# Start of a one-core kernel of eight layers: loads on two queues, one semaphore per purpose, and the first block's values ahead of the constants

### Which function is being tuned?

```python
def block(x):                       # cut to what matters here
    x = x + gate(layernorm(x))      # stage 0: softmax over outer product of two projections
    x = x + top_half_mlp(layernorm(x))       # stage 1
    x = x + deformable_conv(layernorm(x))    # stage 2
    x = x + moe(...); x = x + attention(...); x = x + moe(...)   # stages 3, 4, 5
    x = x + conv3x3(layernorm(x), w / sigma)                     # stage 6
    x = x + moe(...)                                             # stage 7

def tensor_norm(K, a, b, c, num_iters=20):   # sigma, complex power iteration
    for i in range(num_iters):
        d = norm(einsum('oihw,o,i,h->w', K, a*, b*, c*)); c = norm(... 'oihw,o,i,w->h')
        b = norm(... 'oihw,o,h,w->i');                    a = norm(... 'oihw,i,h,w->o')
    d = norm(...); return abs(einsum('oihw,o,i,h,w->', K, a*, b*, c*, d*))
```

### Which lines change?

- The one semaphore `first_loaded` becomes six: one each for block 0, block 1, `Ko`, the start vectors (`sigma_loaded`), the gate weights (`gate_loaded`) and the biases (`bias_loaded`). Each engine waits for what it reads.
- SP issues block 0, `Ko`, half of the gate weights, block 1, the biases, then the rest. ACT issues the three start vectors and the other half of the gate weights, behind its table load.
- POOL makes `ident` first and raises `consts_ready` to 1. The zeros follow. Then `sigma_start`, `rstd` of block 0, the rest of the constants (`later_constants`, which raises `consts_ready` to 2), sigma's matrix, and `rstd` of block 1.
- DVE normalises block 0 first. `kernel_columns` (the copies to `Ki`) and `gate_weights` follow, then the split of block 0, the statistics of block 1, the derived constants (`constants`), and the values of block 1.
- PE turns block 0 ahead of sigma's first products, which go to bank 5, since bank 6 holds the turned block.
- In `gate_weights` the three casts go ahead of the three subtractions. The fill of `before` is 0.0 instead of -0.5; the instruction stays the same.

```diff
-        first_loaded = sem("first_loaded")
+        x0_loaded = sem("x0_loaded")
+        x1_loaded = sem("x1_loaded")
+        ko_loaded = sem("ko_loaded")
+        sigma_loaded = sem("sigma_loaded")
+        gate_loaded = sem("gate_loaded")
+        bias_loaded = sem("bias_loaded")
...
-        first_loads = [
+        gate_bias_loads = [
             (gbias[:, 0:1], bcast(a["L0_conv_b1"], P)), (gbias[:, 1:2], bcast(a["L0_conv_b2"], P)),
             (gbias[:, 2:3], bcast(a["L0_conv_b3"], P)), (gbias[:, 3:4], bcast(a["L0_ffn_br"], P)),
-            (Ko[:], a["L3_conv_w"].rearrange("o i h w -> o i (h w)")),
-            (va[:], a["u1"]), (vb[:], a["u2"]),
+        ]
+        sigma_loads = [
+            (vb[:], a["u2"]), (va[:], a["u1"]),
             (ubc[:].rearrange("p h r -> p (h r)"), bcast(a["u3"].rearrange("h r -> (h r)"), P)),
         ]
+        gate_loads = {}
...
-            for b in range(2):
-                sp.dma_start(X[:, NT * b:NT * b + NT, :], x_v[:, NT * b:NT * b + NT, :]).then_inc(first_loaded, 16)
-            for dst, src in first_loads:
-                sp.dma_start(dst, src).then_inc(first_loaded, 16)
+            sp.dma_start(X[:, 0:NT, :], x_v[:, 0:NT, :]).then_inc(x0_loaded, 16)
+            sp.dma_start(Ko[:], a["L3_conv_w"].rearrange("o i h w -> o i (h w)")).then_inc(ko_loaded, 16)
+            for dst, src in gate_loads[0]:
+                sp.dma_start(dst, src).then_inc(gate_loaded, 16)
+            sp.dma_start(X[:, NT:2 * NT, :], x_v[:, NT:2 * NT, :]).then_inc(x1_loaded, 16)
+            for dst, src in gate_bias_loads:
+                sp.dma_start(dst, src).then_inc(bias_loaded, 16)
             for b in range(2, NB):
...
-            pool.memset(OMK_cols[:].bitcast(F32), 0.0)
+            pool.memset(ident[:], 0.0)
+            pool.memset(ones[:], 1.0)
+            pool.memset(neghalf[:], -0.5)
+            pool.memset(half[:], 0.5)
+            link(pool.memset(minus1[:], -1.0))
+            link(pool.affine_select(out=ident[:], in_=ident[:], compare_op=ALU.not_equal, fill=1.0, base=0,
+                                    pattern=[[-1, P]], channel_multiplier=1))
+            pool.nop().then_inc(consts_ready, 1)
             pool.memset(omb[:], 0.0)
             pool.memset(b2b[:], 0.0)
             pool.memset(c6b[:], 0.0)
             pool.memset(W2[5][:], 0.0).then_inc(w2_zeroed, 1)
-            pool.memset(ones[:], 1.0)
-            pool.memset(neghalf[:], -0.5)
-            pool.memset(half[:], 0.5)
-            pool.memset(minus1[:], -1.0)
             pool.memset(euler[:], 2.718281828459045)
+            pool.memset(OMK_cols[:].bitcast(F32), 0.0)
...
+            def later_constants():
+                link(pool.memset(spread[:], 0.0))
+                link(pool.tensor_copy(identb[:], ident[:]))
+                link(pool.memset(before[:], 0.5))
+                link(pool.affine_select(out=before[:], in_=before[:], compare_op=ALU.is_gt, fill=0.0, base=0,
+                                        pattern=[[P, 2], [-1, PIX]], channel_multiplier=1))
...
+                pool.nop().then_inc(consts_ready, 1)
...
-            pool.wait_ge(first_loaded, 16 * (2 + len(first_loads)))
-            link(pool.tensor_scalar(vb[:, 1:2], vb[:, 1:2], -1.0, None, ALU.mult))
-            link(pool.tensor_copy(vc[:], ubc[:].rearrange("p h r -> p r h")))
-            pool.nop().then_inc(ch_req, 1)
-            pool.wait_ge(ch_act, 2)
-            link(pool.tensor_copy(Mm[:].rearrange("p r k -> p (r k)"), msum[:, 0:2 * TAPS]))
-            rewind()
+            def sigma_start():
+                pool.wait_ge(sigma_loaded, 16 * len(sigma_loads))
+                link(pool.tensor_scalar(vb[:, 1:2], vb[:, 1:2], -1.0, None, ALU.mult))
+                link(pool.tensor_copy(vc[:], ubc[:].rearrange("p h r -> p r h")))
+                pool.nop().then_inc(ch_req, 1)
+
+            def sigma_matrix():
+                pool.wait_ge(ch_act, 2)
+                link(pool.tensor_copy(Mm[:].rearrange("p r k -> p (r k)"), msum[:, 0:2 * TAPS]))
+                rewind()
...
+            sigma_start()
             prep(0, 0)
+            later_constants()
+            sigma_matrix()
...
-            act.wait_ge(first_loaded, 16 * (2 + len(first_loads)))
+            for dst, src in sigma_loads:
+                act.dma_start(dst, src).then_inc(sigma_loaded, 16)
+            for dst, src in gate_loads[C]:
+                act.dma_start(dst, src).then_inc(gate_loaded, 16)
+            prep(0, 0, 0)
+            act.wait_ge(ko_loaded, 16)
+            slot2(-1, bank[5])
+            act.wait_ge(ch_pe, 2)
+            act.activation(msum[:, 0:2 * TAPS], bank[5][:, 280:280 + 2 * TAPS], ACT.Copy).then_inc(ch_act, 1)
             act.activation(Ko_taps[:], Ko[:].rearrange("o i k -> o k i"), ACT.Copy).then_inc(set_act, 1)
-            slot2(-1, bank[6])
-            act.wait_ge(ch_pe, 2)
-            act.activation(msum[:, 0:2 * TAPS], bank[6][:, 280:280 + 2 * TAPS], ACT.Copy).then_inc(ch_act, 1)
-            prep(0, 0, 0)
             prep(1, 0, 1)
...
-            pe.wait_ge(consts_ready, 2)
-            pe.wait_ge(first_loaded, 16 * (2 + len(first_loads)))
+            pe.wait_ge(consts_ready, 1)
+            pe.wait_ge(ko_loaded, 16)
...
-            pe.wait_ge(set_vec, 1)
-            pe.wait_ge(ch_req, 1)
-            times(Ki, vb, bank[6])
-            pe.wait_ge(ch_act, 1)
-            contract(va, bank[6])
-            pe.wait_ge(set_act, 1)
-            pe.wait_ge(ch_act, 2)
+            def sigma_start():
+                pe.wait_ge(set_vec, 1)
+                pe.wait_ge(ch_req, 1)
+                times(Ki, vb, bank[5])
+                pe.wait_ge(ch_act, 1)
+                pe.wait_ge(sigma_loaded, 16 * len(sigma_loads))
+                contract(va, bank[5])
...
                 gate_rows(0)
+                pe.wait_ge(gate_loaded, 16 * (len(gate_loads[0]) + len(gate_loads[C])))
                 gate_cols(0)
                 prep(1, s, 1)
+                pe.wait_ge(set_act, 1)
+                pe.wait_ge(ch_act, 2)
...
             prep(0, 0, 0)
+            sigma_start()
...
+            def kernel_columns():
+                vec.wait_ge(set_pe, 1)
+                mark(vec.tensor_copy(Ki[:, 0:8, :].rearrange("i k o -> i (k o)"), bank[0][0:C, :]))
+                mark(vec.tensor_copy(Ki[:, 8, :], bank[1][0:C, 0:C]))
+                settle()
+                vec.nop().then_inc(set_vec, 1)
+
+            def gate_weights():
+                vec.wait_ge(gate_loaded, 16 * (len(gate_loads[0]) + len(gate_loads[C])))
+                for j, k in enumerate((0, 2, 3)):
+                    w = gcol[:, k:k + 1].to_broadcast([P, P])
+                    mark(vec.tensor_copy(rep_hi[:, j, :], w))
+                settle()
+                for j, k in enumerate((0, 2, 3)):
+                    w = gcol[:, k:k + 1].to_broadcast([P, P])
+                    mark(vec.tensor_tensor(rep_lo[:, j, :], w, rep_hi[:, j, :].bitcast(F32), ALU.subtract))
+                settle()
+
+            def constants():
+                vec.wait_ge(bias_loaded, 16 * len(gate_bias_loads))
+                vec.wait_ge(consts_ready, 2)
+                mark(vec.tensor_tensor(fold[:], ident[:, 0:C], ident[:, C:P], ALU.add))
...
+            vec.wait_ge(x0_loaded, 16)
             prep_stats(0, 0)
             prep_norm(0, 0, 0)
+            kernel_columns()
+            gate_weights()
...
+                    if s == 0:
+                        vec.wait_ge(x1_loaded, 16)
                     prep_stats(1, s)
+                    if s == 0:
+                        constants()
                     if s == 4:
```

More of the change, by code:

```diff
@@ L390, in metaformer @@
         for rows in (slice(0, C), slice(C, P)):
-            first_loads += [
+            gate_loads[rows.start] = [
                 (gcol[rows, 0:1], col(a["L0_conv_w1"])), (gcol[rows, 1:2], col(a["L0_conv_w2"])),
@@ L479, in _ @@
-            link(pool.affine_select(out=ident[:], in_=ident[:], compare_op=ALU.not_equal, fill=1.0, base=0,
-                                    pattern=[[-1, P]], channel_multiplier=1))
-            link(pool.tensor_copy(identb[:], ident[:]))
-            pool.memset(before[:], 0.5).then_inc(consts_ready, 1)
-            pool.wait_ge(consts_ready, 1)
-            link(pool.affine_select(out=before[:], in_=before[:], compare_op=ALU.is_gt, fill=-0.5, base=0,
-                                    pattern=[[P, 2], [-1, PIX]], channel_multiplier=1))
@@ L501, in _ @@
                     link(pool.affine_select(out=v, in_=v, compare_op=ALU.not_equal, fill=1.0,
[L502 removed]
+                                            base=-IMG * (PARTS + q), pattern=[[0, 8], [-1, IMG]],
                                             channel_multiplier=1))
[L504 to L507 removed]
@@ L508, in _ @@
-            pool.nop().then_inc(consts_ready, 1)
+                pool.nop().then_inc(consts_ready, 1)
             def add(out, x, y):
@@ L1671, in _ @@
             vec.sem_inc(s_ready, 3)
```

(12 more changed lines are left out.)

55 lines of the change are left out of this document (26 added, 29 removed).

### What did one profiled run look like?

How to read it: one execution, slowest core, us unless ns; L and a number is a source line. 1 busy time by engine, 2 the same in 40 slices (tenths; PEclk the granted TensorE clock), 3 DMA queues, 4 the chain that set the end, 5 groups by cost and what they waited for, 6 DMA issues and landing times.

```text
span 1115.5 us, 16688 instructions
## 1 busy us (share of the span) xinstructions
PE 922.0 (83%) x4266; PEld 549.5 (49%) x4266; DVE 682.1 (61%) x2383; ACT 507.4 (45%) x1030; POOL 440.7 (40%) x1234
## 2 busy tenths in 40 slices
PE   2766487758988899899999976889996768999998
PEld 1655365535554545455544444455654554444443
DVE  2887567546455654564488857687765545666642
ACT  1333244446445653564266644344442013666664
POOL 4665666621542436336544401156555322111100
PEclk9999966559889988999799988697877667999999
DMA  4600000000000000000000000000000000000000
GB/s 75 92 1 1 0 0 0 1 1 1 1 1 0 0 0 0 0 1 1 1 1 1 0 1 0 0 1 0 0 1 1 0 0 1 6 5 9 5 5 9
DMA packets 26352, 6.21 MB, mean 6 GB/s; under 512 B 24068, under 2 KB 26244, under 8 KB 26308
## 3 DMA queue, kind: packets, MB, share of 16 engines
q1 hardware_dynamic: 26308, 5.70, 3.0%
HBM read 4.65 MB, written 1.05 MB: 5 GB/s over the span
## 4 chain that ended last, share of the span: by engine, by line
PE 50%; DVE 13%; issue 8%; ACT 4%; POOL 3%; DVEq 1%; ACTq 0%; POOLq 0%; another core or an unknown queue 0%
PE banks L1465 9%; PE banks L1291 6%; PE banks L1175 6%; PE banks L1176 4%; PE banks L1482 3%; PE banks L1489 2%; PE banks L1106 2%; PE banks L1433 2%; DVE weighted L2014 2%; PE banks L1283 2%; DVE summed L2018 2%; DVE V L1740 2%; PE banks L1439 2%; PE banks L1246 1%; PE banks L1279 1%
## 5 line engine op out<-in xcount | busy, mean ns | idle before, releaser
L651 POOL TENSOR_TENSOR rstd<-vareps,neghalf 128x4 f32<-128x4 f32 x64 | 65.9, 1030 | 259.3 <-DVE vareps L1724 254.2
L979 ACT ACTIVATE scratch<-banks,b 128x512 f32<-128x512 f32 x224 | 143.3, 682 | 51.0 <-PE banks L1176 38.6
L1465 PE MATMUL banks<-scratch,W 128*64 128x512 f32 (+1 forms) x448 | 147.2, 642 | 1.4 <-DVE weighted L2014 1.0
L1909 DVE TENSOR_TENSOR scratch<-banks,XR 128x1024 f32<-128x1024 f32 x72 | 87.5, 1224 | 89.7 <-PE banks L1283 63.3
L1175 PE MATMUL banks<-VS,W_hi 128*128 128x512 f32 x240 | 115.2, 480 | 2.1 <-DVE X L2090 1.0
L1176 PE MATMUL banks<-VS,W_lo 128*128 128x512 f32 x240 | 101.4, 422 | 0.0
L2014 DVE SCALAR_TENSOR_TENSOR weighted<-banks,b,cwide 128x512 f32<-128x512 f32 x72 | 54.0, 751 | 70.0 <-PE banks L1465 68.0
L1740 DVE TENSOR_SCALAR V<-X,moments,rstd 128x64 f32 (+1 forms) x256 | 67.5, 328 | 40.6 <-POOL rstd L651 33.5
L1291 PE MATMUL banks<-scratch,region 128*64 128x256 f32 x576 | 88.3, 433 | 3.0 <-DVE scratch L1909 3.0
L990 ACT ACTIVATE cwide<-banks 128x512 f32<-128x512 f32 x96 | 57.5, 599 | 64.9 <-PE banks L1482 64.5
L1175 PEld LDWEIGHTS banks<-VS,W_hi 128*128 128x128 f32 x240 | 48.8, 203 | 50.3 <-issue 25.8
(11 more groups left out here) (290 smaller groups left out, 1997.8 us busy)
## 6 DMA issues: line engine op xcount, KB each, us to landing
W<-in_L_ffn_W SPq DMA_DIRECT2D x3, 512.0 KB
X<-in_x SPq DMA_DIRECT2D x8, 128.0 KB, 2.6
out<-X SPq DMA_DIRECT2D x8, 128.0 KB, 2.0
cwide<-in_L_ffn_W SPq DMA_DIRECT2D x2, 256.0 KB
KC<-in_L_conv_kernel SPq DMA_DIRECT2D x2, 144.0 KB
W<-in_L_ffn_W SPq DMA_DIRECT2D x1, 256.0 KB
cwide<-in_L_ffn_w SPq DMA_DIRECT2D x2, 128.0 KB
Ko<-in_L_conv_w SPq DMA_DIRECT2D x1, 144.0 KB, 3.8
```

The lines of the kernel that those rows point to most:

```text
L651: pool.tensor_tensor(rstd[:], vareps[:], neghalf[:], ALU.pow).then_inc(rstd_ready, 1)
L979: act.activation(hid[:, c % 4, :], bank[c % 2][:, :], ACT.Gelu, bias=b1[s][:, w:w + 1]).then_inc(h_ready, 1)
L1465: ins = pe.matmul(y, W2[s][:, w, :], hid[:, c % 4, :], start=opens, stop=closes, skip_group_check=True)
L1909: vec.tensor_tensor(S[:, k % 3], pair(p), xr, ALU.mult).then_inc(s_ready, 1)
```

### How long did it take before?

| | us |
|---|---|
| median of 3 runs | 1123.42 |
| the three runs | 1124.02, 1123.42, 1118.41 |
| the profiled execution | 1117.29 |
| its span, first to last instruction | 1115.5 |
| TensorE busy | 922.0 (83%) |
| VectorE busy | 682.1 (61%) |
| ScalarE busy | 507.4 (45%) |
| GpSimd busy | 440.7 (40%) |

### What was expected?

The launch was taken as bound by waits, first for the last gate-weight column; the new order's steps summed to `rowmax` at 19.0 instead of 30.08 us, 11 us less, from 1120.8 to 1109.8, taken as 1110 us; range 1103 to 1118.

### Faster or slower?

The edit saved 1.1% of the run time.

| | before | changed |
|---|---|---|
| median of 20 runs each, us | 1122.30 | 1109.57 |
| lowest and highest | 1110.00, 1130.32 | 1100.04, 1126.59 |
| profiled execution | 1117.29 | 1106.04 |
| its span | 1115.5 | 1103.9 |
| first `rowmax` (DVE) | 30.08 | 18.27 |

The ratio is 0.9888, with the interval 0.9864 to 0.9913: 1.1% faster. The medians lie 12.7 us apart, the spans 11.6 us, the starts of the first `rowmax` 11.8 us. In some executions of either kernel the granted clock is lower and the time longer; the ratios leave these out, the medians and extremes don't.

A forecast was written before the change was run, and what follows sets the result against it.

The forecast's parts named there:

- Sigma's vectors: Launch, ACT's queue: third DMA goes out near 3.2 us, lands 2.5 us later, at 5.7 us.
- the bad one: Launch, ACT's DMAs: at worst sigma's vectors land as late as before, 8.1 us, costing 2.4 us.
- the good one: Launch, POOL: at best its zeros decide, by 4.56 us, which gives back 1.1 us.
- step 3: Launch, DVE: `V` of block 0 takes 1.05 us, to 8.5 us; through block 1's statistics at about 12.8 us.
- The new wait: Launch: POOL's later constants take 8.5 us, to 15.9 us; DVE, idle from 12.8 us, waits for them before `constants`.
- Derived constants: Launch, DVE: `constants` take 1.9 us, `V` of block 1 1.05 us; `rowmax` near 19.0 us, second `rstd` near 17.3.
- This step: Launch, PE: projections ready at 17.6 us, 1.3 us ahead of DVE, so sigma behind block 0's turn costs nothing.
- The rival with late gate weights: Launch: ACT's DMAs come after SP's list, weights land near 12.9 us; costs little, within the partial gain's chance 0.12.
- The rest: Launch: earlier issue of six later `X` blocks and the weights, and the new fill of `before`, count nothing.
- The lock: Launch: DVE and POOL share ports under an exclusive lock; up to 2.5 us of the 11 lost, nothing taken.
- the slower rival: Launch: DVE holds up POOL's constants 4.6 times, 8.5 us becoming 39 us; time 1140 us, chance 0.03.
- Given back later: Later stages: TensorE's clock falls for longer, costing 11.7 us, the whole gain; time near 1121 us, chance 0.12.

The follow-up runs named there:

- the kernel of the swapped calls: Changed kernel with POOL's later constants put back ahead of the first `rstd`; 1117.36 us, ratio 0.9986.
- The doubled selects: Changed kernel with the nine selects of `spread` on POOL done twice, same result; 1115.06 us, ratio 0.9943.
- the repeated kernel: Changed kernel as it is, measured a second time for its spread; 1112.75 us, ratio 0.9899.
- the kernel with both moves: Changed kernel with `spread` selects and DVE's derived constants in stage 1, and stage 1's first `rstd` ahead of the front of sigma's iteration; 1108.10 us, ratio 0.9808.

### Why was the prediction right?

The forecast was 1110 us; the median is 1109.57. The mark was to fall by 11 us to 19.0 us; it fell by 11.8 to 18.27. That the launch is worth its time at the end held. That the number came within 0.5 us is luck: the kernel before was taken at 1120.8 us and its median over 20 is 1122.30, the gain was taken at 11 us and is 12.7, and the two misses cancel. Step by step:

1. **Sigma's vectors** were 0.6 us too late. The step put ACT's three DMAs behind its table load, which would end at 2.02 us. The rows have the first at 0.84 us, beside the load; the third goes at 2.08 us, not 3.2, and takes 2.9 us to land, not 2.5. The first `rstd` starts at 5.77 us, not 6.4, and this is most of the 0.7 us by which the mark came early. Of the bounds, the bad one (vectors as late as before, 2.4 us) was far off; of the good one (1.1 us earlier) about half came.
2. **`V` of block 0** took 1.33 us, not 1.05. With POOL's constants not beside it, in the kernel of the swapped calls, it took 0.98. So 0.35 us is what they cost. The end, 8.17 us, is near the 8.5 of step 3 all the same.
3. **The split of block 0** came at 9.96 us and DVE was through at 12.26, against 12.8.
4. **The new wait** is there with the releaser, the place and the size predicted: 3.00 us. POOL's constants took 6.77 to 15.11 us, 8.34 us against 8.5. The doubled selects show that they count fully. What the step left out is 0.15 us from the last select to `fold`.
5. **Derived constants** took 15.26 to 17.23 us, 1.97 us against 1.9, and `V` 1.00 us. The second `rstd` ends at 16.99 us against 17.3.
6. **This step failed.** "Moving sigma behind the turn of block 0, into bank 5, therefore costs nothing": right in sign, but it was argued as if only PE's deadline could matter, and no gain was counted. With sigma first `rowmax` comes 1.37 us later. The bound passes through DVE's own list: the split waits 4.69 us for the turned block, which PE and ACT serve behind sigma, and statistics and `fold` stand behind the split. Since the sum was built in the new order its total was not hurt, but the part's worth was misread. The rival with late gate weights has the same fault: it follows only PE, to 18.8 us. Through DVE's list, by the prediction's own terms, the split ends at 12.9 + 1.4 + 0.9 = 15.2 us, and with statistics, constants and `V` behind it `rowmax` comes at 15.2 + 1.25 + 1.9 + 1.05 = 19.4 us. PE's slack was 1.84 us, not 1.3, since sigma let PE go at 12.93 us, not at 14.0: the 4.7 us counted also held ACT's and POOL's part.
7. **The rest** counted nothing, and nothing shows.

**The lock.** Nothing was taken of the 2.5 us bound, and on the path it cost about nothing: 0.35 us on `V`, covered by DVE's wait for POOL, and 0.2 us on the second `rstd` (1.26 us beside DVE's constants, 1.04 where those had moved to stage 1), covered by DVE's own constants. The four `V` of block 0 in the changed kernel, 6.8 to 7.7 us (ns min/median/max):

```profile
L1769 DVE TENSOR_SCALAR V<-X,moments,rstd x4: 308/351/659, 6.8 to 7.5; 128x64 f32<-128x64 f32 x4
```

Only the last is long, and it runs beside the second fill (`before`, 7.59 to 8.12 us); the first, which starts 0.07 us into the fill of `spread` (6.77 to 7.18 us), takes 393 ns. The Trainium skill, "SBUF — State Buffer", section "Who interferes with whom", has the one that comes second fully blocked, and only for certain pairs of instructions; the prediction left these limits out. The trace agrees in part: one `V` of four was held up, but the first was not kept waiting to 7.18 us, as a full block would have it. The prediction's bound by the whole of DVE's work was some seven times the 0.35 us seen. POOL's constants were hardly held up (8.34 us beside DVE, and 5.66 to 13.93 us, 8.27 us, with DVE waiting, in the kernel of the swapped calls), which leaves nothing of the slower rival.

**Given back later** did not come, but its ground was real. The first `omt` of stage 2 kept 11.9 us, the last 10.2, the first `VM` of a later stage 16.5, the span 11.6; the repeated kernel ends 7.2 us later from the same marks, with a lower clock in the later stages. That nothing can be lost in the first 147 us held too. From 120 to 147 us the clock reads 0.63 in the changed kernel and 1.00 in the one before, and the products of `VS` and `W_hi` take 614 and 628 ns there.

**Parts of the gain.** The order on POOL is worth 6.4 us, the order on PE and ACT 1.4 us, the second queue 0.85 us, the semaphores alone nothing. These are the losses when one part is undone; they need not add up to 11.8. What remains, some 3 us, belongs to orders that weren't undone one by one: block 0 ahead of the gate weights on DVE, the order of SP's DMAs, `ident` first on POOL. Which of them carries it isn't shown.

### What carries over to other kernels?

A semaphore for each purpose gains nothing until the first thing in each engine's list is what lands first; follow one mark through every engine's list, and ask what is queued behind each wait on the waiting engine itself, not only who waits for the product. Deferred constants do not become free. They become the next wait, and when they are moved once more they may stand in front of something tighter. With 7 us between two profiled executions of one kernel, judge steps of 1 us by marks ahead of the noisy stages, and don't claim them as time.

### What did the runs show of the hardware?

- A DMA on ACT's queue was issued at 0.84 us while the table load (0.81 to 2.09 us) ran. Its issue took 0.57 us, as on SP (0.58 us with one queue).
- The granted clock reads 1.00 from 15 to 100 us and from 1000 to 1100 us, in both kernels, yet the same form takes 628 ns in the first stretch and 394 late. Matmuls of this shape start 0.43 us apart in the changed kernel's first block (13.88, 14.31) and 0.23 us apart late (1001.43, 1001.66, 1001.89). That fits the lower of the clock's two levels at the start and the higher one late; the column alone doesn't show it. The tile view of the changed kernel, 15 to 100 us (ns min/median/max):

```profile
L1193 PE MATMUL banks<-VS,rep_lo x14: 628/628/632, 22.9 to 90.2; 128*128 128x512 f32 x14
```

- DVE and POOL slow each other by very different amounts: four `V` took 1.33 us beside two fills and a cast, 2.50 beside a conversion and a subtraction of 576 columns, 0.98 alone and 0.99 to 1.05 beside POOL's small products; POOL's `Mm` went from 0.37 to 0.64 us beside DVE's `select`. A group of three selects with its pauses took 1.45 us while DVE worked (from 10.93 us) and 1.43 us while it stood (from 12.38), but in stage 1, in the kernel with both moves, two of them took 1.01 us beside DVE's products of `wrow` and `before`, against 0.81.
- The same kernel, with equal marks up to 202 us, ended 7.2 us apart in two executions.
